# Two gated layers on one core: spectral products spread into the first attention's end, values of layer 1 projected after the experts, routing steps reordered

## The diff under test

Sixteen spectral matrix products are taken one by one from a list: ten replace the idle products of the first attention's tail, four follow the tail, two stand behind the turned context of layer 1. The choice of the expert is made for seven of eight tile pairs during the tail and for the last pair afterwards. The slot's tile row and its place within the tile come from a rounding with a large constant in place of four steps with integers; the table of experts by tile (`tile_e`, which releases the `w1` loads) moves behind the one-hot of the tile row. The values of layer 1 are projected after the last expert product, in place of twenty idle products, and copied by VectorE between the first statistics; sixteen idle products stand where they were projected.

```diff
-            def spectral(part, oc):
+            spectral_parts = [(part, oc, n) for part in range(2) for oc in range(DC) for n in range(2 * DC)]
+
+            def spectral(count):
                 pe.wait_ge(dft_in, 16 * 5)
...
+                pe.wait_ge(L[0]["pt_ev"], UNITS)
+                for _ in range(count):
+                    part, oc, n = spectral_parts.pop(0)
...
+                def fill(idle, spectral_count):
+                    if l == 0:
+                        spectral(spectral_count)
+                    else:
+                        keep_warm(score_ps[:, 0, :], idle)
...
                             if isinstance(j, int) and 4 * j + k == UNITS + 4:
-                                keep_warm(score_ps[:, 0, :], 2)
+                                fill(2, 1)
...
                         if isinstance(j, int) and 4 * j + k in (UNITS + 4, UNITS + 6):
-                            keep_warm(score_ps[:, 0, :], (4 * j + k - UNITS) // 2 - 1)
+                            fill((4 * j + k - UNITS) // 2 - 1, 1)
...
                             if isinstance(j, int) and 4 * j + k in (UNITS + 3, UNITS + 5, UNITS + 7):
-                                keep_warm(score_ps[:, 0, :], 3)
+                                fill(3, (4 * j + k - UNITS + 1) // 4 + 1)
...
             attend(0)
-            keep_warm(score_ps[:, 0, :], 6)
-            pe.wait_ge(hots_made, 1)
+            spectral(4)
+            pe.wait_ge(hots_made, 2)
...
             turn_context(1)
-            pe.wait_ge(L[0]["pt_ev"], UNITS)
-            for part in range(2):
-                for oc in range(DC):
-                    spectral(part, oc)
+            spectral(len(spectral_parts))
             project_keys(1)
...
             pe.wait_ge(ar_ev, 2)
-            prepare_values(1, 1)
-            prepare_values(1, 0)
+            keep_warm(out_ps, 16)
...
             i.then_inc(m_done, 1)
-            keep_warm(out_ps, 20)
+            prepare_values(1, 1)
+            pe.wait_ge(m_ready, 1)
+            prepare_values(1, 0)
             attend(1)
...
             def first_stats(l):
                 for m in range(3):
+                    if l == 1 and m == 0:
+                        prepare_values(1, 1)
                     if m == 2:
                         norm_x(l, 0, 0, 0)
                         norm_x(l, 0, 1, 1)
+                        if l == 1:
+                            prepare_values(1, 0)
...
+            def choose(first, last):
...
+                link(nc.vector.tensor_reduce(top, own, AX_X, ALU.max))
+                link(nc.vector.tensor_tensor(part(te(1)), own, tops, ALU.is_equal))
+                link(nc.vector.tensor_tensor(part(te(1)), part(te(1)), c8(C_RANK), ALU.mult))
+                link(nc.vector.tensor_tensor(part(te(1)), part(te(1)), c8(C_LAST), ALU.max))
+                link(nc.vector.tensor_reduce(top, part(te(1)), AX_X, ALU.max))
+                nc.vector.tensor_tensor(part(te(2)), part(te(1)), tops, ALU.is_equal).then_inc(hots_made, 1)
...
+                    if l == 0 and isinstance(j, int) and 4 * j + k == UNITS + 6:
+                        dve.wait_ge(pen_done, UNITS)
+                        dve.wait_ge(s["po_read"], NT - B)
+                        choose(0, NJ - 1)
...
+            choose(NJ - 1, NJ)
...
-            link(nc.vector.tensor_copy(slot_u[:, :], top))
-            link(nc.vector.tensor_scalar(slot_lo[:, :], slot_u[:, :], P - 1, None, ALU.bitwise_and))
-            link(nc.vector.tensor_copy(low, slot_lo[:, :]))
-            link(nc.vector.tensor_tensor(tile_row, top, low, ALU.subtract))
+            link(nc.vector.tensor_scalar(tile_row, top, 0.5 - P // 2, ROUND, ALU.add, ALU.add))
+            nc.vector.scalar_tensor_tensor(out=low, in0=tile_row, scalar=-ROUND, in1=top, op0=ALU.add, op1=ALU.subtract
+                                           ).then_inc(low_made, 1)
```

More of the change, by code:

```diff
@@ L43 @@
 MASKED = -1e38
+ROUND = 1.5 * 2 ** 30
 C_ID, C_TRI, C_ONE, C_KM, C_VM = 0, P, 2 * P, 3 * P, 3 * P + QH
@@ L118, in flamingo_kernel @@
         gb = sb("gb", [P, 2, NE])
-        slot_u = sb("slot_u", [P, NT], U32)
-        slot_lo = sb("slot_lo", [P, NT], U32)
         row_u = sb("row_u", [P, 2, MT], U32)
@@ L205, in flamingo_kernel @@
         L = [{n: sem(f"{n}_{l}") for n in names} for l in range(2)]
-        in_x, fb_done = sem("in_x"), sem("fb_done")
+        low_made, in_x, fb_done = sem("low_made"), sem("in_x"), sem("fb_done")
         hots_made, route_done, slots, row_ready = [sem(n) for n in ("hots_made", "route_done", "slots", "row_ready")]
@@ L460, in prepare_values @@
                 t.then_inc(s["v_done"], 1)
-            def spectral(part, oc):
+            spectral_parts = [(part, oc, n) for part in range(2) for oc in range(DC) for n in range(2 * DC)]
+            def spectral(count):
                 pe.wait_ge(dft_in, 16 * 5)
[L465 to L472, removed]
+                pe.wait_ge(L[0]["pt_ev"], UNITS)
+                for _ in range(count):
+                    part, oc, n = spectral_parts.pop(0)
+                    w, f = (((wfr, dft[0]), (wfi, dft[1])), ((wfi, dft[0]), (wfr, dft[2])))[part][n // DC]
+                    i = nc.tensor.matmul(pt_ps[:, part, oc * D:(oc + 1) * D], w[:, n % DC, oc * P:(oc + 1) * P],
+                                         f[:, n % DC, :], start=(n == 0), stop=(n == 2 * DC - 1))
+                    if n == 2 * DC - 1:
+                        i.then_inc(ar_done, 1)
             def attend(l):
@@ L514, in turn_weighted @@
                         if l == 1 and isinstance(j, int) and 4 * j + k == LAG_T:
-                            pe.wait_ge(m_ready, 1)
+                            pe.wait_ge(s["v_ready"], B * DC)
                         for w in range(NW):
@@ L681, in _ @@
                 if t % 4 == 0:
-                    pe.wait_ge(hots_made, 2 + t // 4 + 1)
+                    pe.wait_ge(hots_made, 3 + t // 4 + 1)
                 i = nc.tensor.matmul(o_ps[:, 1, 2 * P:2 * P + 2 * MT], lo_hot[:, t, :],
@@ L729, in _ @@
             turn_xs(1, 1)
-            pe.wait_ge(L[1]["v_ready"], B * DC)
             def turn(t, parity):
@@ L1127, in find_no_key, with te, et, part @@
                 link(nc.vector.tensor_tensor(gb[:, 0, :], gb[:, 0, :], gb[:, 1, :], ALU.add))
+            def te(i):
+                return rt[:, i, :].rearrange("p (t e) -> p t e", e=NE)
+            def et(i):
+                return rt[:, i, :].rearrange("p (e t) -> p e t", e=NE)
+            def choose(first, last):
+                n = last - first
+                def part(tile):
+                    return tile.rearrange("p (b j) e -> p b j e", b=B)[:, :, first:last, :]
+                def c8(at):
+                    return cst[:, at:at + NE].unsqueeze(1).unsqueeze(1).to_broadcast([P, B, n, NE])
+                top = rt[:, 3, 0:NT].rearrange("p (b j) -> p b j", b=B)[:, :, first:last]
+                tops = top.unsqueeze(3).to_broadcast([P, B, n, NE])
+                own = logit[:, :, :].rearrange("p (b j) e -> p b j e", b=B)[:, :, first:last, :]
+                link(nc.vector.tensor_reduce(top, own, AX_X, ALU.max))
[4 more added lines that the diff above has]
+                nc.vector.tensor_tensor(part(te(2)), part(te(1)), tops, ALU.is_equal).then_inc(hots_made, 1)
             def attend(l):
@@ L1315, in _ @@
             link(nc.vector.tensor_tensor_scan(ends, cst[:, C_ONE:C_ONE + NE], n_tiles, 0.0, ALU.mult, ALU.add))
[L1316 to L1320, removed]
             link(nc.vector.tensor_tensor(start, ends, n_tiles, ALU.subtract))
@@ L1340, in _ @@
                 tile_row.unsqueeze(2).to_broadcast([P, NT, MT]), ALU.is_equal).then_inc(one_made, 1)
+            cmp_ = rt[:, 1:3, :].rearrange("p i n -> p (i n)")[:, 0:MT * (NE - 1)].rearrange("p (t e) -> p t e", t=MT)
+            link(nc.vector.tensor_tensor(cmp_, cst[:, C_TILE:C_TILE + MT].unsqueeze(2).to_broadcast([P, MT, NE - 1]),
+                                         ends[:, 0:NE - 1].unsqueeze(1).to_broadcast([P, MT, NE - 1]), ALU.is_ge))
+            link(nc.vector.tensor_reduce(rt[:, 5, 0:MT], cmp_, AX_X, ALU.add))
+            nc.vector.tensor_copy(tile_e[:, 0:MT], rt[:, 5, 0:MT]).then_inc(slots, 2)
             dve.wait_ge(one_made, 1)
@@ L1343, in _ @@
                                     ).then_inc(hots_made, 1)
+            dve.wait_ge(low_made, 1)
             for q in range(4):
@@ L1431, in _constants @@
     c[:, C_TILE:C_TILE + MT] = np.arange(MT)
-    c[:, C_IOTA:C_IOTA + P] = np.arange(P)
-    c[:, C_TILE_ROW:C_TILE_ROW + MT] = P * np.arange(MT)
+    c[:, C_IOTA:C_IOTA + P] = -np.arange(P)
+    c[:, C_TILE_ROW:C_TILE_ROW + MT] = P * np.arange(MT) + ROUND
     c[:, C_TOKEN_TILE:C_TOKEN_TILE + NT] = 1 + np.arange(NT)
```

## The program it belongs to

```python
x = x + tanh(g_xattn[0]) * L0_xattn(layernorm(x), ctx, ctx, bias, mask, ...)   # softmax(q k / 4 + bias) v, causal
# experts: top = argmax(h @ gate_w.T + gate_b + expert_bias); y = relu(h @ w1[top] + b1[top]) @ w2[top] + b2[top]
x = x + tanh(g_ffn[0]) * L0_ffn(layernorm(x), ...)
x = x + tanh(g_xattn[1]) * L1_xattn(layernorm(x), ctx, ctx, ...)
# spectral: real(ifft(fft(h) @ (w_freq_real + i w_freq_imag))) + bias
x = x + tanh(g_ffn[1]) * L1_ffn(layernorm(x), ...)
```

## The kernel as it stood

| | |
|---|---|
| time, median of 3 | 516.59 us |
| the profiled execution's own time | 514.53 us |
| span of that execution | 512.7 us |
| mean granted TensorE clock | 0.996 |
| PE busy | 484.0 us (94%) |
| DVE busy | 287.9 us (56%) |
| ACT busy | 242.4 us (47%) |
| POOL busy | 183.0 us (36%) |
| chain that ended last | PE 76%, DVE 12%, ACT 4%, issue 3%, DMA 3% |

### One profiled run, no edit

How to read it: one execution, slowest core, us unless ns; L and a number is a source line. 1 busy time by engine, 2 the same in 40 slices (tenths; PEclk the granted TensorE clock), 3 DMA queues, 4 the chain that set the end, 5 groups by cost and what they waited for, 6 DMA issues and landing times.

```text
span 512.7 us, 11314 instructions
## 1 busy us (share of the span) xinstructions
PE 484.0 (94%) x3489; PEld 437.0 (85%) x3490; DVE 287.9 (56%) x686; ACT 242.4 (47%) x709; POOL 183.0 (36%) x272
## 2 busy tenths in 40 slices
PE   8889999999998999999999999999789999999996
PEld 7678888888886889999999999998679888889894
DVE  0677777778754835222122221222799898998654
ACT  1379988889861122122212221120477666665531
POOL 4555765656521132223232322112222434342332
PEclk9899999999999999999999999999999999999999
DMA  7999905017062546656556556613200000000001
GB/s 191 268 303 314 272 33 175 20 30 248 22 211 79 184 130 222 207 186 182 215 207 204 171 206 213 207 42 104 81 1 2 11 22 10 20 10 22 12 22 41
DMA packets 50811, 65.37 MB, mean 128 GB/s; under 512 B 4926, under 2 KB 42298, under 8 KB 50778
## 3 DMA queue, kind: packets, MB, share of 16 engines
q1 hardware_dynamic: 44954, 56.09, 34.9%
q0 software_dynamic: 2416, 6.43, 3.5%
q10 hardware_dynamic: 3408, 2.44, 1.5%
HBM read 57.73 MB, written 7.21 MB: 127 GB/s over the span
## 4 chain that ended last, share of the span: by engine, by line
PE 76%; DVE 12%; ACT 4%; issue 3%; DMA 3%; POOL 0%; DVEq 0%; SPq 0%; ACTq 0%; POOLq 0%
PE o_ps L722 16%; PE o_ps L533 11%; PE score_ps L711 8%; PE pt_ps L711 8%; PE pt_ps L517 6%; PE in_ps L488 5%; PE out_ps L617 5%; PE score_ps L575 4%; PE out_ps L548 2%; DVE mx_sb L1194 2%; PE out_ps L600 2%; DMA w_sb<-in_L_xattn_wq_dram 2%; PE score_ps L571 2%; DVE s_sb L1202 2%; PE score_ps L419 1%
## 5 line engine op out<-in xcount | busy, mean ns | idle before, releaser
L722 PE MATMUL o_ps<-wide,hT 128*128 x368 | 83.3, 379 | 0.7 <-DVE ys_sb L1376 0.7
L533 PEld LDWEIGHTS o_ps<-vblk,pt_sb 124*128 124x128 f32 x640 | 78.6, 192 | 2.5 <-ACT pt_sb L755 1.0
L533 PE MATMUL o_ps<-vblk,pt_sb 124*128 124x51 f32 x640 | 78.1, 269 | 0.8 <-ACT pt_sb L755 0.8
L722 PEld LDWEIGHTS o_ps<-wide,hT 128*128 128x128 f32 x368 | 68.1, 190 | 9.4 <-issue 1.1
L803 ACT ACTIVATE s_sb<-s_sb,mx_sb 128x77 f32<-128x77 f32 x256 | 67.3, 356 | 0.0
L755 ACT ACTIVATE pt_sb<-pt_ps 124x640 f32<-124x640 f32 x64 | 44.7, 698 | 24.4 <-PE pt_ps L517 24.0
L913 POOL DMA_INDIRECT expert_y<-ys_sb,row_u x23 | 23.2, 1009 | 82.3 <-DVE ys_sb L1376 82.3
L921 POOL TENSOR_TENSOR po_ve<-po_mv,power 128x1 f32<-128x1 f32 x32 | 7.0, 219 | 115.1 <-DVE po_mv L1264 115.1
L517 PE MATMUL pt_ps<-cst,s_sb 128*124 128x128 f32 x320 | 46.2, 275 | 0.7 <-ACT pt_sb L755 0.7
L711 PEld LDWEIGHTS score_ps<-xnT_sb,w_sb 128*128 128x128 f32 x384 | 44.7, 192 | 1.4 <-ACT xnT_sb L755 0.8
L711 PE MATMUL score_ps<-xnT_sb,w_sb 128*128 128x128 f32 x384 | 44.9, 275 | 0.6 <-ACT xnT_sb L755 0.6
(11 more groups left out here) (178 smaller groups left out, 834.9 us busy)
## 6 DMA issues: line engine op xcount, KB each, us to landing
w_sb<-in_L_ffn_w_dram SPq DMA_DIRECT2D x23, 1024.0 KB, 4.9
wide<-in_fside_Bx16xSxS_dram SPq DMA_DIRECT2D x8, 1232.0 KB, 12.3
wide<-in_L_ffn_w_dram SPq DMA_DIRECT2D x8, 1024.0 KB, 7.3
w_sb<-expert_y SPq DMA_DIRECT2D x8, 256.0 KB, 4.3
out_dram<-x_sb SPq DMA_DIRECT2D x16, 128.0 KB, 1.9
b2t_sb<-in_L_ffn_b_dram SPq DMA_DIRECT2D x12, 128.0 KB, 2.9
b2s_sb<-in_L_ffn_b_dram SPq DMA_DIRECT2D x11, 128.0 KB, 3.1
x_sb<-in_x_dram SPq DMA_DIRECT2D x4, 256.0 KB, 9.0
```

The lines of the kernel that those rows point to most:

```text
L533: t = nc.tensor.matmul(o_ps[:, b, at:at + WH * HV], pt_sb[0:TW, kv % 2, w * P:(w + 1) * P], vblk[0:TW, b, w, c, :, :].rearrange("p h e -> ...
L722: i = nc.tensor.matmul(o_ps[:, 0, 0:D], hT_sb[parity][:, f, :], w2_sb[:, bass.ds(e * (FC * D) + f * D, D)], start=(f == 0), stop=(f == FC ...
```

## Measured

The kernel now needs 0.69% more time.

| | before | after |
|---|---|---|
| time, median of 20 runs each | 516.23 us | 519.52 us |
| the profiled execution's own time | 514.53 us | 518.32 us |
| span of that execution | 512.7 us | 516.5 us |
| mean granted TensorE clock | 0.996 | 0.982 |

The ratio of after to before is 1.0069, with a 95% interval from 1.0052 to 1.0085: slower by 3.3 us in the medians, where 516.3 us had been forecast, in a range that ended at 519.3 us. The change's own times lay between 517.61 and 524.27 us.

The account below looks back on a forecast made before the run. Bound by a chain of short steps from first attention to experts, and the few microseconds before the second attention. Terms 0.5 - 0.5 - 0.8 + 0.3 + 0.3, about -0.2 us, gave 516.3 us, between 513.8 and 519.3 us 8 times in 10.

Parts of the forecast that it names:

- The tail: First attention's end: ten spectral products replace fourteen idle ones, putting about 1.0 us more ahead of the last token tile's logits.
- The shorter routing: Routing behind the first attention: the shorter slot steps give back 0.5 us, with the tile table only moved behind them.
- The step that failed: Ahead of the experts: w1 loads start some 3.4 us later and meet the first gather, taken as 0.3 us lost.
- The rival: Before the one-hot products: TensorE idle about 4 us, clock halves, idle products 3.6 us longer, about 521 us; slower-by-over-1% chance 0.09.
- this exchange: Ahead of the experts: value projections of 4.39 us give way to sixteen idle products of about 3.6 us, at most 0.8 us won.
- The value copy of VectorE ahead of the first addition: Behind the experts: a copy of about 0.7 us stands ahead of the first addition, for 0.3 us more.
- moving them: Spectral products, 7.12 us for 16, ran off the chain during the routing steps; moving them buys nothing by itself.

## Review

### Why the prediction was wrong

The main cause of the 3.3 us is two losses that the change sets off and the prediction took for little or not at all: a late first gather, and a fall of TensorE's clock at the second attention's start. With the second `w1` load, and the two small bias loads queued behind it, held until the first gather had landed, the kernel stood 1.9 us above the kernel before (518.22 against 516.30 us); with five idle products behind the late value products, 2.2 us (518.63 against 516.45 us); with both, 0.8 us, a ratio of 1.0009 [0.9992, 1.0026]. So the gather is worth about 1.4 us and the clock about 1.1 us of the 3.3 us, each for itself, and 2.5 us together. By the intervals neither edit alone is clear of the noise (ratios 1.0038 [1.0021, 1.0055] and 1.0044 [1.0024, 1.0064], against 1.0069 [1.0052, 1.0085] for the change); both together are. The remaining 0.8 us is not settled: the interval of that ratio holds 1, and in the traces the way from the first weighing of values to the end took 476.5 us with both, 476.8 us before and 479.8 us after.

- **The tail: right in kind, too large.** The prediction put 1.0 us ahead of the last logits, as ten spectral products replace fourteen idle ones. The traces show 0.6 us: the logits came 1.44 us later, and 0.82 us of that stood there before the tail. The choice made ahead for seven of eight tile pairs paid that back: from the last logits to VectorE's first step behind the counts it took 168.29 - 166.02 = 2.3 us after and 167.50 - 164.58 = 2.9 us before.
- **The shorter routing: right, and better than forecast.** From that step to the first row of the second one-hot factor it took 5.7 us after (174.03 - 168.29) and 7.0 us before (174.51 - 167.50), 1.3 us less against a forecast of 0.5 us. The first factor, `hi_hot`, no longer runs on VectorE at the same time as on GpSimd and takes 0.40 us in place of 1.06 us.
- **The step that failed: "the w1 loads ... start some 3.4 us later and then meet this gather; I take 0.3 us for it".** The meeting was seen, the term mis-sized. The loads were issued at 174.82 us, 3.7 us later; the gather, issued at 178.14 us, took 6.17 us, and 2.79 us with the table early again and 18 more idle products on TensorE. At the experts' start this is 2.1 us: with the second load held, the first hidden products came 17.3 us behind the last logits in place of 19.4 us. It hid the whole gain of the routing. In the kernel before, the same three table steps moved late, and nothing else, cost 6.5 us (522.47 against 516.01 us).
- **The rival was half right.** The prediction feared that the idle stretch before the one-hot products would lower the clock. It did, to 0.50 from 174 to 178 us, and the sixteen idle products took 5.74 us in place of the 3.6 us assumed. But TensorE still waited 1.97 us for the gather behind them, so the late gather hid the slow stretch: with 18 more idle products ahead of the one-hot products the clock held there, the gather was as late (6.39 us), and the kernel became slower (523.44 us), above all because the clock then fell in the wait, in front of real work (the first hidden products took 6.27 us in place of 3.84 us). With the second `w1` load held the slow stretch showed: the idle products took 5.58 us and ended last, where the value products had taken 4.39 us. So the 0.8 us that the prediction counted as won by this exchange became a loss of about 1.2 us.
- **A term that was missing: the second attention's start.** The value copy of VectorE ahead of the first addition was forecast at 0.3 us; the traces show 360.20 us against 356.90 us, 3.3 us later, with the experts' start 2.9 us later: 0.4 us, near enough. But the later normalised tokens and the changed lead-over left TensorE idle for 1.32 us in place of 0.91 us, and behind it the granted clock was 0.89 and 0.69 from 362 to 370 us, where it had been 1.00. From the first hidden products to the end it took 0.9 us more in that profile: 0.3 us up to the second attention's first tokens (177.5 against 177.2 us) and 0.6 us behind them. In the other profiles of kernels with late values it took from 0.2 to 5.4 us more, up to 2.4 us of it in slow first hidden products behind a late gather. In all three profiles with the old twenty idle products there the clock stayed at 1.00.

The spectral products had not been on the chain of the kernel before, so nothing was forecast from moving them, and no run moves them alone. In the changed kernel four of them stand on the chain between the last logits and the routing sums (1.83 us from 165.98 us).

The Trainium skill's page "DMA: Bandwidth & Descriptors", section "Queues, rings and completion order", has each DMA engine take turns between the queues that have work for it. By that rule packets of the gather would have gone between those of the loads. The trace of the changed kernel does not bear this out: from 178 to 182 us the queue of the loads moved 1.63 MB and the queue of the gather nothing, and the gather's first packet came 4.1 to 4.4 us behind its issue, where it came 1.7 to 2.0 us behind it in the kernel before, whose loads were nearly done. Why the gather waited is not shown.

### What to carry to other kernels

A step off the chain of waits can release a transfer: before it is moved behind the chain, ask what its transfer will then meet, for here a short gather behind two loads of 1 MB came 2.1 us late at the experts' start, more than the 1.3 us that the shorter routing had gained. It also matters where idle products stand: with five of them in the last gap ahead of the second attention the clock stayed at 1.00 there, while eighteen ahead of a wait for a late transfer made the kernel 3.9 us slower. A change that shortens one stage is best checked at the stage behind it, as a late transfer hides the gain, and the clock can fall in the wait for it.

### What the runs showed of the hardware that was not expected

- A wait for a late gather can be paid twice, and its length alone does not settle that. Behind a wait of 4.09 us (18 more idle products) the first hidden products took 6.27 us, behind 4.27 us (the kernel before with the table late) 5.37 us, behind 1.36 us (five idle products behind the values) 5.43 us, and behind 1.97 us (the changed kernel) 3.84 us, as in the kernel before.
- The clock at the second attention's start is not settled by the length of the idle stretch alone: 1.32 us of idle stood there in three profiles, and over 362 to 370 us the clock stayed at 1.00 in one (the table early again), was 0.89 and 0.69 in another (the changed kernel), and 0.50 and 0.74 in the third (the second `w1` load held).
- The tensor-scalar product for `hi_hot` (128 x 368) took 1.06 us on VectorE whenever GpSimd's product of the same size began within 0.05 us of it, and 0.40 us when GpSimd had started 0.77 us earlier; GpSimd's took 0.81 to 0.83 us either way. The Trainium skill's page "SBUF — State Buffer", section "Who interferes with whom", has the two engines share a port pair; when VectorE runs in a mode that uses both its ports, the pair goes whole to the one that issues first, and the other waits. The traces agree that one of them is held up. By the starts in their rows it was VectorE, which had begun 0.05 us ahead, so on the order they do not bear the rule out, unless these starts are not the order of issue.
- Work that starts at half the clock can bring it back on the way: the forty value products, moved early again with the table (from 180.32 us), took 7.15 us in place of 4.55 us, at a granted clock of 0.50 up to 185 us and of 1.00 from 186 us on.
